# Normalising the softmax probabilities on GpSimd, with the queue entries issued one per unit

## The chip, the cores and the metric

The kernel runs on one core of a Trainium2 chip. Five engines work side by side on it: TensorE (PE) multiplies matrices, VectorE (DVE), ScalarE (ACT) and GpSimd (POOL) work elementwise, and SyncE (SP) issues DMAs. Each has its own instruction stream, and semaphores join them. The metric is the device time of one execution in microseconds. The kernel before was timed three times.

## The reference

A transformer layer in fp32 on 16 batches of 512 tokens of width 256. Its output is x + attention(layernorm(x)) + ffn(layernorm(x)); the ffn is a shared expert plus a mixture of 7 routed experts (top 2, limited capacity). The change lies in the attention and in the queue of the routed tokens:

```
s = einsum('bhid,bhjd->bhij', q * scale, k)        # 16 heads of 64
gm = max(s, axis=-1, keepdims=True)                # over all 512 columns, masked ones too
p = where(causal_mask, 0.0, exp(s - gm))
out = einsum('bhij,bhjd->bhid', p, v) / (sum(p, axis=-1, keepdims=True) + 1e-8)
x + out @ Wo + bo + ...
xe = zeros(...).at[idx, pos_c].set(h[tok], mode='drop')   # tokens entered in the queues of their experts
```

## The kernel before

There are three phases, one after the other, with a barrier between them: the norms with the shared expert (to about 630 us), the attention (to about 2660 us), and the routed experts. The change is in the attention.

The attention takes each batch as 8 pairs of heads, and each pair as 4 **units**. A unit is one block of 128 query rows (qb = 0 to 3) of both heads of a pair; it needs the first (qb + 1) * 128 key columns. So a batch has 32 units, and there are 512 in all. A unit passes the engines in this order:

1. PE `scores`: two heads, two matmuls each, into one of 2 PSUM slots.
2. DVE `maxima` (L1074), then `mask` (L1082): the causal block is added to the diagonal.
3. ACT `exps` (L1182): exp into `probs`, one of 4 slots in SBUF, and the row sums into `den`.
4. DVE `add_eps` (L1087) and `invert` (L1091) on 128 x 2 numbers: the reciprocal sums `rden`.
5. DVE `normalise` (L1097): each head's probabilities times its reciprocal sum, in place.
6. PE `turn` (L992): transposes of `probs` into PSUM; ACT `turned` (L1192) copies them out.
7. PE `values` (L1005), and later the output projection, whose result ACT copies into `part` (L1166) and POOL adds into `ao` (L1266, L1269). Once per batch POOL sends `ao` to the output by an accumulating DMA (L1276).

Each engine has its own function `batch(b, steps)`, which walks through the steps u of a batch; the order of work is written out by hand there. In step u, PE does scores(u+2) and turn(u-1); DVE does maxima and mask of u+2, add_eps, invert and normalise of u+1; ACT does turned(u-1) and exps(u+2). Between them in each step lies one `piece`: a projection of q, k or v for a pair ahead (q at qb = 2, k at qb = 3), or a quarter of the output projection. q and k leave DVE as high and low parts (L1066, L1069), and SP moves them by DMA into stacks (`a_q_stack`, `a_k_stack`) that the first scores of a later pair need. All semaphore waits are on counts.

`over_batches` makes batch 0 straight code, batches 1 to 14 a loop (`Fori`), batch 15 and a tail of 10 steps straight code again. So each engine jumps back 13 times to the head of its loop. In the built program the body of DVE's loop has 277 instructions, that of ACT's 262, of POOL's 60.

POOL also enters the tokens of a batch in the queue in DRAM: `enter(b)` (L1246) at step 10 copies the entries and slots and issues 8 indirect DMAs in a row (L1254), then waits for all of them. After the last batch POOL gathers the first tokens of the routed experts (`gather_first`, L1395; its DMAs carry line L1389).

Of the kernel before, what the change touches and what calls it, by code (L numbers as in the profile page):

```python
# [6 lines left out]
ALU = mybir.AluOpType  # L7
# [6 lines left out]
U32 = mybir.dt.uint32  # L14

P = 128
# [778 lines left out]
def phase_attention(nc, env, ahead):  # L795
# [21 lines left out]
    with ExitStack() as cx:  # L817
# [233 lines left out]
        def _(dve):  # L1051
# [70 lines left out]
            for step in (add_eps, invert, normalise):  # L1122
                step(0, 0)

            def batch(b, steps):
                for u in range(steps):
# [13 lines left out]
                    if summed:  # L1140
                        normalise(b, u + 1)
# [93 lines left out]
        def _(pool):  # L1235
            PER = TOP_K * NB
            entries = env.entry[:].rearrange("p (k t) o -> p k t o", k=TOP_K)
# [8 lines left out]
            def enter(b):  # L1246
# [3 lines left out]
                pool.wait_ge(slots_copied, b * 2 + 2)  # L1250
                pool.sem_inc(turnstile, 1)
                for n in range(PER):
                    k, j = divmod(n, NB)
                    nc.gpsimd.indirect_dma_start(  # L1254
                        out=env.queue_dram, out_offset=bass.IndirectOffsetOnAxis(ap=slot8[:, k, j:j + 1].bitcast(U32), axis=0),
                        in_=entry8[:, k, j, :], in_offset=None, bounds_check=env.SLOTS - 1, oob_is_err=False,
                        compute_op=ALU.bypass).then_inc(scattered, 16)
                pool.wait_ge(scattered, b * (16 * PER) + 16 * PER)

# [18 lines left out]
            def batch(b, steps):  # L1278
                for u in range(steps):
                    kind, g, half = piece_at(u)  # L1280
                    if u == 2 * NB + 2 and has_unit(b, 0):
                        enter(b)
                        if not has_unit(b, UNITS):
                            pool.sem_inc(entered, 1)
                    if kind != "o" or not has_piece(b, u):
                        continue
# [528 lines left out]
```

## Time and profile before

| | |
|---|---|
| times of three runs | 3041.99, 3045.94, 3049.96 us (median 3045.94) |
| span of the profiled execution | 3044.2 us; its own device time is not listed apart from these three, so the span stands 1.7 us under the median |
| busy | PE 2825.1 us (93%), DVE 2072.7 (68%), ACT 1682.7 (55%), POOL 550.5 (18%) |
| DMA moved | 301.87 MB, mean 99 GB/s |

The page of the profile names line, engine, operation and tile of each group of instructions, and what ended the idle time before them. Idle time of an engine that does not bound the kernel costs nothing, so the table says only that PE is the engine to watch; the rows further down say what it waits for. A releaser called "issue" means that the engine waited for nothing that the profile shows.

### The profile page before, as it was taken

To read this page: it belongs to the slowest core of one execution; us is meant where nothing else is said; L and a number is where in the kernel's file an instruction comes from. 1 tells how busy PE (TensorE), PEld (TensorE's weight loads), DVE (VectorE), ACT (ScalarE), POOL (GpSimd) and SP (SyncE) were. 2 spreads that over 40 slices of the span, in tenths; PEclk is the share of its full clock that TensorE was granted. 3 is DMA by queue.
4 is the path that set the end of the run, shared out by engine and by line. 5 is a ranking of instruction groups with operands and counts; after the bars stand their busy time and mean duration, and the time that the engine had idled before them with its cause. 6 is when DMAs were issued, how large, how long until landed. Compare 5 with 4: busy or idle time off the path is not lost. (4 is left out here: it accounts for less than half of the span.)

```text
span 3044.2 us, 52504 instructions
## 1 busy us (share of the span) xinstructions
PE 2825.1 (93%) x17305; PEld 2318.3 (76%) x17305; DVE 2072.7 (68%) x4604; ACT 1682.7 (55%) x3921; POOL 550.5 (18%) x456
## 2 busy tenths in 40 slices
PE   6999999969999999999999999999999999789998
PEld 5888888856777777777777777777777777589997
DVE  6555555457877777787877777777777787554442
ACT  3444444336666666666666666666666666554442
POOL 3211122020102021010110111202101021223332
PEclk9999999989999999999999999999999999999999
DMA  4212222044544445454454454545445444443431
GB/s 158 69 69 76 71 79 71 29 109 99 114 103 111 111 110 118 108 112 108 109 114 107 110 113 103 116 111 110 111 103 114 108 110 109 103 117 72 111 71 20
DMA packets 162830, 301.87 MB, mean 99 GB/s; under 512 B 31279, under 2 KB 86848, under 8 KB 162702
## 3 DMA queue, kind: packets, MB, share of 16 engines
q1 hardware_dynamic: 141422, 281.62, 36.3%
q0 software_dynamic: 21280, 18.89, 4.3%
q8 instruction: 37, 0.61, 0.1%
q14 instruction: 91, 0.75, 0.1%
HBM read 60.23 MB, written 39.06 MB: 33 GB/s over the span
## 5 line engine op out<-in xcount | busy, mean ns | idle before, releaser
L1074 DVE TENSOR_REDUCE a_nmax<-a_s_ps 128x2 f32<-128x1024 f32 x512 | 623.0, 1217 | 220.8 <-PE a_s_ps L982 201.6
L1182 ACT ACTIVATE a_probs<-a_s_ps,a_nmax 128x128 f32<-128x128 f32 (+3 forms) x1024 | 529.6, 525 | 163.0 <-DVE a_s_ps L1082 150.9
L981 PE MATMUL a_s_ps<-a_k_stack,a_q_stack 128*128 128x512 f32 x1024 | 430.4, 420 | 135.6 <-DMA a_k_stack<-a_k_halves 103.6
L1097 DVE TENSOR_SCALAR a_probs<-a_probs,a_rden 128x128 f32<-128x128 f32 (+3 forms) x1024 | 407.4, 440 | 9.2
L982 PE MATMUL a_s_ps<-a_k_stack,a_q_stack 128*128 128x512 f32 x1024 | 404.8, 395 | 0.0
L981 PEld LDWEIGHTS a_s_ps<-a_k_stack,a_q_stack 128*128 128x128 f32 x1024 | 193.7, 189 | 268.2 <-DMA a_k_stack<-a_k_halves 103.5
L1269 POOL TENSOR_TENSOR a_ao<-a_ao,a_part 128x512 f32<-128x512 f32 x96 | 127.5, 1328 | 1333.9 <-ACT a_part L1166 1333.9
L992 PE MATMUL a_pt_ps<-ident,a_probs 128*128 128x128 f32 x2560 | 364.5, 273 | 3.0 <-ACT a_pT L1192 2.9
L992 PEld LDWEIGHTS a_pt_ps<-ident,a_probs 128*128 128x128 f32 x2560 | 311.3, 141 | 73.5 <-issue 4.7
L1192 ACT COPY a_pT<-a_pt_ps 128x256 f32<-128x256 f32 (+3 forms) x256 | 177.4, 693 | 201.8 <-PE a_pt_ps L992 201.8
L960 PE MATMUL a_pj_ps<-a_x_hi,a_w_hi 128*128 128x512 f32 x512 | 226.9, 443 | 14.6 <-DVE a_x_lo L1056 10.2
L1192 ACT COPY pT<-a_pt_ps 128x256 f32<-128x256 f32 (+3 forms) x256 | 177.2, 692 | 105.4 <-PE a_pt_ps L992 105.2
L1082 DVE TENSOR_TENSOR a_s_ps<-a_s_ps,causal 128x256 f32<-128x256 f32 x512 | 223.0, 436 | 0.1
L982 PEld LDWEIGHTS a_s_ps<-a_k_stack,a_q_stack 128*128 128x128 f32 x1024 | 194.2, 190 | 28.5
L452 PE MATMUL n_ab_ps<-n_x_hi,n_w_hi 128*128 128x512 f32 x512 | 205.1, 401 | 4.1 <-DVE n_x_lo L666 3.5
L1182 ACT ACTIVATION_READ_ACCUMULATOR a_probs<-a_s_ps,a_nmax 128x1 f32 x1024 | 206.8, 202 | 0.0
L960 PE MATMUL a_pj_ps<-a_x_hi,a_w_lo 128*128 128x512 f32 x512 | 206.1, 403 | 0.0
L960 PE MATMUL a_pj_ps<-a_x_lo,a_w_hi 128*128 128x512 f32 x512 | 204.5, 399 | 0.0
L452 PE MATMUL n_ab_ps<-n_x_lo,n_w_hi 128*128 128x512 f32 x512 | 200.9, 392 | 0.0
L452 PE MATMUL n_ab_ps<-n_x_hi,n_w_lo 128*128 128x512 f32 x512 | 200.9, 392 | 0.0
L671 DVE TENSOR_TENSOR n_gated<-n_silu,n_ab_ps 128x512 f32<-128x512 f32 x128 | 87.9, 687 | 165.8 <-ACT n_silu L535 164.4
L535 ACT ACTIVATE n_silu<-n_ab_ps 128x512 f32<-128x512 f32 x128 | 76.5, 598 | 199.3 <-PE n_ab_ps L452 199.3
(163 smaller groups left out, 6730.5 us busy)
## 6 DMA issues: line engine op xcount, KB each, us to landing
a_k_stack<-a_k_halves SPq DMA_DIRECT2D x512, 256.0 KB
a_q_stack<-a_q_halves SPq DMA_DIRECT2D x512, 128.0 KB
pT<-in_L_ffn_W SPq DMA_DIRECT2D x14, 1024.0 KB, 6.5
n_x<-in_L_attn_x SPq DMA_DIRECT2D x16, 512.0 KB, 6.4
n_base<-in_L_attn_x SPq DMA_DIRECT2D x16, 512.0 KB, 4.3
xnT_dram<-n_xnT SPq DMA_DIRECT2D x16, 512.0 KB, 5.5
h_dram<-n_h SPq DMA_DIRECT2D x16, 512.0 KB, 5.1
out<-n_base SPq DMA_DIRECT2D x16, 512.0 KB, 2.9
```

The costliest lines, as they stand in the source:

```text
L452: last = nc.tensor.matmul(ab_ps[:, f % 2, m, :], w[:, m, k, f * P:(f + 1) * P], x[:, s, k, :], start=n == 0, stop=n == len(passes) - 1)
L671: nc.vector.tensor_tensor(gated[:, f % 2, :], silu[:, f % 2, :], ab_ps[:, f % 2, 1, :], ALU.mult).then_inc(g_done, 1)
L960: last = nc.tensor.matmul(pj_ps[:], w[:, m, c, r * P:(r + 1) * P], x[:, c, :], start=n == 0, stop=n == len(passes) - 1)
L981: nc.tensor.matmul(s_ps[:, u % S_RING, h, :], lhsT, k_st[:, p % 2, h, 0, :], start=True, stop=False)
L982: last = nc.tensor.matmul(s_ps[:, u % S_RING, h, :], lhsT, k_st[:, p % 2, h, 1, :], start=False, stop=True)
L992: last = nc.tensor.transpose(pt_ps[:, h, k * P:(k + 1) * P], probs[:, u % P_RING, h, k * P:(k + 1) * P], env.ident[:])
L1074: nc.vector.tensor_reduce(nmax[:, u % P_RING, :], s_ps[:, u % S_RING], AX_X, ALU.max, negate=True)\
L1082: nc.vector.tensor_tensor(diagonal, diagonal, env.causal[:], ALU.add).then_inc(masked, 1)
L1097: last = nc.vector.tensor_scalar(pr, pr, rden[:, u % P_RING, h:h + 1], None, ALU.mult)
L1182: last = nc.scalar.activation(probs[:, u % P_RING, h, 0:n], s_ps[:, u % S_RING, h, 0:n], ACT.Exp, bias=nmax[:, u % P_RING, h:h + 1], accum ...
L1192: nc.scalar.copy(pT[p % 2][:, :, 0:qb + 1, qb * P:(qb + 1) * P], src).then_inc(pt_evac, 1)
L1269: nc.gpsimd.tensor_tensor(both, both, part[:, half], ALU.add).then_inc(part_added, 1)
```

## The change

`normalise` moves from DVE's stream to POOL's. The arithmetic is the same: two multiplications per unit, by the per-partition reciprocal sum. POOL waits for `rden_ready`, multiplies, and increments `normed`, on which PE's `turn` waits as before. In step u it now does normalise(u+1) first, then entries if there are any, then its piece of the output sum.

`enter` is split. `copy_entries` (two small copies) comes at step 10 and waits for the entries of the batch before; the eight indirect DMAs come one per step at steps 11 to 18. The wait for them stands a batch later, in the next `copy_entries`, except in the last batch, where it stands at step 21. `add_batch` stays at step 9.

```
-            def normalise(b, u):
-                dve.wait_ge(rden_ready, b * UNITS + (u + 1))
-                for h in range(2):
-                    pr = probs[:, u % P_RING, h, 0:(u % NB + 1) * P]
-                    last = nc.vector.tensor_scalar(pr, pr, rden[:, u % P_RING, h:h + 1], None, ALU.mult)
-                last.then_inc(normed, 1)
...
-                    if summed:
-                        normalise(b, u + 1)
...
+            ENTER_AT = 2 * NB + 3
...
+            def normalise(b, u):
+                pool.wait_ge(rden_ready, b * UNITS + (u + 1))
+                pool.sem_inc(turnstile, 1)
+                for h in range(2):
+                    pr = probs[:, u % P_RING, h, 0:(u % NB + 1) * P]
+                    last = nc.gpsimd.tensor_scalar(pr, pr, rden[:, u % P_RING, h:h + 1], None, ALU.mult)
+                last.then_inc(normed, 1)
+
+            def copy_entries(b):
+
+                pool.wait_ge(scattered, b * (16 * PER))
+                pool.sem_inc(turnstile, 1)
                 nc.gpsimd.tensor_copy(entry8[:], entries[:, :, bass.ds(b * NB, NB)]).then_inc(slots_copied, 1)
                 nc.gpsimd.tensor_copy(slot8[:], slots[:, :, bass.ds(b * NB, NB)]).then_inc(slots_copied, 1)
...
+            normalise(0, 0)
...
-                    if u == 2 * NB + 2 and has_unit(b, 0):
-                        enter(b)
-                        if not has_unit(b, UNITS):
+                    if has_unit(b, u + 1):
+                        normalise(b, u + 1)
+                    if has_unit(b, 0):
+                        if u == ENTER_AT - 1:
+                            copy_entries(b)
+                        if ENTER_AT <= u < ENTER_AT + PER:
+                            enter(b, u - ENTER_AT)
+                        if u == ENTER_AT + PER + 2 and not has_unit(b, UNITS):
+                            pool.wait_ge(scattered, (b + 1) * (16 * PER))
                             pool.sem_inc(entered, 1)
```

In the instruction streams it looks as follows. First VectorE at the head of its loop over the batches, in the kernel before; L1074 is the maxima, L1087 add_eps, L1082 the mask, L1091 the reciprocal, L1097 the normalising:

```order
L907 UNCONDITIONAL_BRANCH
L907 ISA
L1074 TENSOR_REDUCE a_nmax<-a_s_ps 128x2 [waits a_s_done]
L1085 REGISTER_ALU
L1087 TENSOR_SCALAR a_den<-a_den 128x2 [waits a_exp_done]
L1082 TENSOR_TENSOR a_s_ps<-a_s_ps,causal 128x2x128 [waits a_max_done]
L1091 RECIPROCAL a_rden<-a_den 128x2 [waits a_den_step]
L1097 TENSOR_SCALAR a_probs<-a_probs,a_rden 128x256 [waits a_rden_ready]
L1097 TENSOR_SCALAR a_probs<-a_probs,a_rden 128x256
L1073 REGISTER_ALU
L1074 TENSOR_REDUCE a_nmax<-a_s_ps 128x2 [waits a_s_done]
```

The same place in the changed kernel:

```order
L907 UNCONDITIONAL_BRANCH
L907 ISA
L1074 TENSOR_REDUCE a_nmax<-a_s_ps 128x2 [waits a_s_done]
L1085 REGISTER_ALU
L1087 TENSOR_SCALAR a_den<-a_den 128x2 [waits a_exp_done]
L1082 TENSOR_TENSOR a_s_ps<-a_s_ps,causal 128x2x128 [waits a_max_done]
L1091 RECIPROCAL a_rden<-a_den 128x2 [waits a_den_step]
L1073 REGISTER_ALU
L1074 TENSOR_REDUCE a_nmax<-a_s_ps 128x2 [waits a_s_done]
```

The two multiplications of each unit are gone. The body of DVE's loop falls from 277 instructions to 213, and its head lies 66 instructions earlier in the stream, since batch 0 ahead of it has lost its own. The streams of PE, ACT and SP stay as they were.

Now GpSimd inside its loop, at step 9 and the steps after it, in the kernel before (L1269 and L1266 add the output projection, L1276 sends the batch, L1248 and L1249 copy entries, L1254 issues them):

```order
L1269 TENSOR_TENSOR a_ao<-a_ao,a_part 128x512 [waits a_pj_evac,a_part_added]
L1273 REGISTER_ALU
L1276 ISA [waits a_part_added]
L1276 DMA out<-a_ao 128x4x256
L1248 ISA
L1248 COPY a_entry<-entry 128x24
L1249 ISA
L1249 COPY a_slot<-write_slot 128x8
L1250 ISA
L1254 DMA queue_dram<-a_entry,a_slot 5248x3 [waits a_slots_copied]
L1254 DMA queue_dram<-a_entry,a_slot 5248x3 x7
```

The same place in the changed kernel (the lines are shifted: L1275 adds, L1282 sends, L1243 normalises, L1250 and L1251 copy, L1259 issues):

```order
L1275 TENSOR_TENSOR a_ao<-a_ao,a_part 128x512 [waits a_pj_evac,a_part_added]
L1279 REGISTER_ALU
L1282 ISA [waits a_part_added]
L1282 DMA out<-a_ao 128x4x256
L1243 TENSOR_SCALAR a_probs<-a_probs,a_rden 128x512 [waits a_rden_ready]
L1243 TENSOR_SCALAR a_probs<-a_probs,a_rden 128x512
L1248 REGISTER_ALU
L1250 ISA [waits a_scattered]
L1250 COPY a_entry<-entry 128x24
L1251 ISA
L1251 COPY a_slot<-write_slot 128x8
L1239 REGISTER_ALU
```

Behind it one indirect DMA follows each unit's two multiplications, eight times. The body of POOL's loop grows from 60 instructions to 181.

## Rows read from the trace of the kernel before

**Rows 1.** The attention: busy (count) of PE, PEld, DVE, ACT, POOL; PEclk; DMA share; GB/s

```profile
660.00:2660.00 2000.00, 1854.53 (x11214) 1419.46 (x11213) 1534.88 (x3466) 1254.73 (x3206) 306.00 (x306) 0.99 0.48 110
```

**Rows 2.** PE's waits in 660 to 2660: total us, times, longest

```profile
PE a_s_ps L981 <- DMA a_k_stack<-a_k_halves: 101.1, 112, 3.2
PE a_s_ps L981 <- ACT a_probs L1182: 32.0, 17, 2.7
```

**Rows 3.** Normalising alone in that stretch: DVE's busy us

```profile
660.00:2660.00 2000.00, 407.39 (x1024) 0.99 0.48 110
```

**Rows 4.** Groups of DVE there: busy, mean ns, idle before them and its releasers

```profile
L1074 DVE TENSOR_REDUCE a_nmax<-a_s_ps 128x2 f32<-128x1024 f32 x511 | 621.7, 1217 | 212.7 <-PE a_s_ps L982 193.5 <-issue 18.9
...
L1097 DVE TENSOR_SCALAR a_probs<-a_probs,a_rden 128x384 f32<-128x384 f32 x256 | 112.2, 480 | 4.6
...
L1087 DVE TENSOR_SCALAR a_den<-a_den 128x2 f32<-128x2 f32 x512 | 101.5, 198 | 35.7 <-issue 35.1 <-ACT a_probs L1182 0.7
L1069 DVE TENSOR_TENSOR a_k_halves<-a_pj_ps,a_k_halves 128x512 fp32r<-128x512 f32 x127 | 87.8, 691 | 96.3 <-ACT a_k_halves L1174 96.2
```

**Rows 5.** The head of the loop: start, duration, idle before, releaser

```profile
1533.10 0.47 DVE L1097 TENSOR_SCALAR a_probs<-a_probs,a_rden 128x128 f32<-128x128 f32 x2
1533.49 0.68 DVE L1102 TENSOR_TENSOR a_o_lo<-a_ot_ps,a_o_hi 128x512 fp32r<-128x512 f32 x1
1535.59 1.22 DVE L1074 TENSOR_REDUCE a_nmax<-a_s_ps 128x2 f32<-128x1024 f32 x1 [1.42 <-issue]
1539.17 0.17 DVE L1087 TENSOR_SCALAR a_den<-a_den 128x2 f32<-128x2 f32 x1 [2.36 <-issue]
...
1533.66 1.02 ACT L1192 COPY a_pT<-a_pt_ps 128x1024 f32<-128x1024 f32 x1 [0.29 <-PE a_pt_ps L992]
...
1541.07 0.49 PE L981 MATMUL a_s_ps<-a_k_stack,a_q_stack 128*128 128x512 f32 x1 [1.78 <-ACT a_probs L1182]
```

**Rows 6.** PE's first scores of a pair, at four places of the timeline

```profile
921.62 0.79 PE L981 MATMUL a_s_ps<-a_k_stack,a_q_stack 128*128 128x512 f32 x1 [2.44 <-ACT a_probs L1182]
...
1187.13 0.50 PE L981 MATMUL a_s_ps<-a_k_stack,a_q_stack 128*128 128x512 f32 x1 [0.73 <-DMA a_k_stack<-a_k_halves]
...
1278.50 0.50 PE L981 MATMUL a_s_ps<-a_k_stack,a_q_stack 128*128 128x512 f32 x1 [0.74 <-DMA a_k_stack<-a_k_halves]
...
2410.60 0.49 PE L981 MATMUL a_s_ps<-a_k_stack,a_q_stack 128*128 128x512 f32 x1 [1.85 <-ACT a_probs L1182]
```

**Rows 7.** The 4 us after the wait at 1664, columns as in rows 1

```profile
1664.00:1668.00 4.00, 3.60 (x13) 3.00 (x14) 3.96 (x7) 2.94 (x9) 1.28 (x1) 0.70 0.04 17
```

**Rows 8.** Groups of POOL over the whole span, columns as in rows 4

```profile
L1254 POOL DMA_INDIRECT queue_dram<-a_entry,a_slot x128 | 128.0, 1000 | 48.7 <-issue 35.1 <-POOL a_slot L1249 13.6
L1269 POOL TENSOR_TENSOR a_ao<-a_ao,a_part 128x512 f32<-128x512 f32 x96 | 127.5, 1328 | 1333.9 <-ACT a_part L1166 1333.9
...
L1266 POOL COPY a_ao<-a_part 128x512 f32<-128x512 f32 x32 | 19.6, 612 | 294.5 <-ACT a_part L1166 294.5
```

**Rows 9.** A unit with 512 columns: its reciprocals, then its transposes

```profile
1527.66 0.15 DVE L1091 RECIPROCAL a_rden<-a_den 128x2 f32<-128x2 f32 x1
...
1532.59 1.03 PE L992 MATMUL a_pt_ps<-ident,a_probs 128*128 128x128 f32 x8
```

**Rows 10.** DVE and POOL at the same moment, twice

```profile
1541.93 1.28 POOL L1269 TENSOR_TENSOR a_ao<-a_ao,a_part 128x512 f32<-128x512 f32 x1 [4.63 <-ACT a_part L1166]
1542.09 1.67 DVE L1097 TENSOR_SCALAR a_probs<-a_probs,a_rden 128x384 f32<-128x384 f32 x2
...
1569.91 1.27 POOL L1269 TENSOR_TENSOR a_ao<-a_ao,a_part 128x512 f32<-128x512 f32 x1 [1.06 <-ACT a_part L1166]
1570.06 1.15 DVE L1087 TENSOR_SCALAR a_den<-a_den 128x2 f32<-128x2 f32 x1
```

**Rows 11.** The end of the attention: POOL's last gather, its next addition

```profile
2633.89 0.99 POOL L1389 DMA_INDIRECT tokens<-h_dram,queue  x1 [0.30 <-issue]
2644.07 1.28 POOL L1269 TENSOR_TENSOR a_ao<-a_ao,a_part 128x512 f32<-128x512 f32 x1 [9.19 <-ACT a_part L1166]
```

More of the change, by code:

```diff
@@ L1121, in _ @@
             mask(0, 1)
-            for step in (add_eps, invert, normalise):
-                step(0, 0)
+            add_eps(0, 0)
+            invert(0, 0)
             def batch(b, steps):
@@ L1244, in _, with enter @@
                 nc.gpsimd.tensor_tensor(lo, stage(n), hi.bitcast(F32), ALU.subtract).then_inc(w_ready[n], 1)
-            def enter(b):
+            def normalise(b, u):
[8 more added lines that the diff above has]
+                pool.sem_inc(turnstile, 1)
                 nc.gpsimd.tensor_copy(entry8[:], entries[:, :, bass.ds(b * NB, NB)]).then_inc(slots_copied, 1)
                 nc.gpsimd.tensor_copy(slot8[:], slots[:, :, bass.ds(b * NB, NB)]).then_inc(slots_copied, 1)
[L1250 to L1258, printed above, removed]
+            def enter(b, n):
+                if n == 0:
+                    pool.wait_ge(slots_copied, b * 2 + 2)
+                    pool.sem_inc(turnstile, 1)
+                k, j = divmod(n, NB)
+                nc.gpsimd.indirect_dma_start(
+                    out=env.queue_dram, out_offset=bass.IndirectOffsetOnAxis(ap=slot8[:, k, j:j + 1].bitcast(U32), axis=0),
+                    in_=entry8[:, k, j, :], in_offset=None, bounds_check=env.SLOTS - 1, oob_is_err=False,
+                    compute_op=ALU.bypass).then_inc(scattered, 16)
+            normalise(0, 0)
             def add_part(b, g, half, used):
@@ L1280, in batch @@
                     kind, g, half = piece_at(u)
-                    if u == 2 * NB + 2 and has_unit(b, 0):
-                        enter(b)
-                        if not has_unit(b, UNITS):
-                            pool.sem_inc(entered, 1)
-                    if kind != "o" or not has_piece(b, u):
-                        continue
-                    if g == 0 and half == 0 and has_pair(b, -1):
-                        pool.wait_ge(ao_out, b * 16)
-                        pool.sem_inc(turnstile, 1)
-                    add_part(b, g, half, uses_before(b, u))
-                    if g == -1 and half == 1:
+                    if has_unit(b, u + 1):
[7 more added lines that the diff above has]
+                            pool.wait_ge(scattered, (b + 1) * (16 * PER))
+                            pool.sem_inc(entered, 1)
+                    if kind == "o" and has_piece(b, u):
+                        if g == 0 and half == 0 and has_pair(b, -1):
+                            pool.wait_ge(ao_out, b * 16)
+                            pool.sem_inc(turnstile, 1)
+                        add_part(b, g, half, uses_before(b, u))
+                    if u == 2 * NB + 1 and has_pair(b, -1):
                         add_batch(b)
```

## The prediction, made before the changed kernel ran

> **What bounds the kernel now.** I read the attention as one stretch first, then PE's waits in it, then DVE's groups, and last the timeline at the places where PE waits. The stretch shows PE busy 1854.5 of 2000 us, DVE 1534.9, ACT 1254.7, POOL 306.0 [rows 1]. So PE bounds it, and only PE's 145 us of idle time can be won, however much work leaves DVE. Those 145 us have two large owners [rows 2]. 101.1 us in 112 waits are for the DMA that fills the k stack: about 0.8 us at the first scores of nearly every pair. 32.0 us in 17 waits are for ACT's exps.
>
> The DMA wait is out of this change's reach. The DMA starts when DVE has made the low part of k (L1069), and DVE has there waited for ACT's high part: 96.2 us over 127 instructions, 0.76 us each [rows 4]. An earlier DVE waits longer at the same spot.
>
> The wait for the exps comes from the loop over the batches. At its head DVE stops twice with nothing to wait for: 1.42 us before the first maxima and, one instruction later, 2.36 us before add_eps [rows 5]. The groups give 18.9 us and 35.1 us in all under "issue" [rows 4]: 1.45 and 2.70 us for each of 13 jumps back. Behind them the mask, ACT's exps and PE's scores are late, and PE waits 1.78 us [rows 5] to 2.44 us [rows 6] there, where another pair would wait about 0.8 us for the DMA.
>
> **What a loop head costs in all.** From the head at 921.62 to that at 2410.60 are 12 batches: 1488.98 / 12 = 124.08 us. Six pairs free of a head took 1278.50 - 1187.13 = 91.37 us, 15.23 each, so 8 pairs make 121.82 us [rows 6]. A batch has 2.26 us above that. I leave 0.3 us of it to the entries' burst of DMAs (an allowance), and 1.96 us is the head's. That is more than the longer wait alone, since TensorE's clock can drop after it: in the 4 us after the wait at 1664 the granted clock is 0.70, a mix of its two levels of 1.2 and 2.4 GHz, against 0.99 over the attention [rows 7, 1].
>
> **The change, part by part.**
>
> *DVE loses normalise.* 1024 instructions, 407.4 us [rows 3]. In an ordinary pair this hides behind PE and is worth nothing. At the head of the loop it decides. The multiplication just ahead of the jump (two of 128 columns, about 0.39 us of DVE's time) is gone [rows 5], so DVE arrives that much earlier: 13 x 0.39 = 5 us, if the stops stay. But I expect the stops to go. They are bound to a place in the code and not to jumping as such: the second always stands between the same two instructions (all of the 35.1 us lie in the one group of add_eps [rows 4]), and ACT makes the same jump back, with a body of 262 instructions against DVE's 277, and starts its first copy after the usual 0.29 us on PE [rows 5]. The change takes 64 instructions out of DVE's body and moves its head 66 forward, away from the place. Without stops the mask is ready about 3.8 us earlier, more than PE's wait, and PE is left with the DMA wait of any pair. Gain: 13 x 1.96 = 25.5 us. The bounds are 0 (the stops stay and something eats the 0.39) and 13 x 2.26 = 29 us. I take 25.
>
> The Trainium skill, in Runtime: NRT & Kernel Launch, Instruction fetch mechanics, says that an engine other than PE holds two blocks of 256 instructions, fetched in sequence, and that a taken branch out of these blocks waits for a fetch. By that rule a body of 277 can lie over three blocks and stop twice, while one of 213 lies over at most two and need not stop at all; the sum would be the same 25 us. No row here shows the size of a block.
>
> *POOL gains normalise.* The trace has no such instruction on POOL. Its nearest rows are a copy of 512 columns at 612 ns and an addition of 512 at 1328 ns [rows 8], so 1.2 to 2.6 ns per column. A multiplication by a per-partition number reads one large input, as the copy does, and I take 1.2. A pair has 2 x (128 + 256 + 384 + 512) = 2560 columns: 3.1 us of POOL's time (6.6 us at the addition's rate) in 15.2 us. POOL has 306 us of work in 2000 now, so it stays free. What counts is the delay. A unit of 512 columns has its reciprocals at 1527.81 and PE turns it at 1532.59: 4.78 us for 1.2 us of work (2.7 at the dear rate) [rows 9]. Cost: 0. Even with an addition (1.33) and an entry (1.0 + 0.3) ahead in the queue of the engine, 1.2 + 1.33 + 1.3 = 3.8 us fit into 4.78.
>
> *The two engines hold each other.* Two multiplications of 384 columns on DVE took 1.67 us while POOL added, where the mean of two is 0.96; and the tiny add_eps took 1.15 instead of 0.17 us, until POOL's addition ended [rows 4, 5, 10]. So after the change add_eps can be held by a multiplication on POOL. The Trainium skill, in SBUF — State Buffer, Who interferes with whom, calls this an exclusive lock on a shared port pair, kept for a whole instruction, between GpSimd and those DVE operations that use two ports or two SBUF inputs; the maxima and the mask, which read PSUM, would be free of it. By it moving work from DVE to GpSimd helps less than the busy times say. Here the next add_eps comes a step later (15.2 / 4 = 3.8 us) than the reciprocals that start POOL's work of 0.3 to 2.7 us, so it rarely meets it, and a hit of about 1 us is hidden: DVE idles 193.5 us for PE's scores in this stretch [rows 4]. Cost: 0, bounds -1 to +10 us.
>
> *Entries one per unit.* The same 8 DMAs of 1.0 us and two copies per batch [rows 8]. They follow the multiplications in POOL's stream; a unit's multiplications wait at most 1.3 us for one. The wait a batch later is long fulfilled. Cost 0, bounds -4 (13 bursts of 0.3) to +4.
>
> *The end.* The six gathers ended at 2634.88 while POOL was free, 9.2 us ahead of its next addition [rows 11]. Now they come behind the last normalise, so that addition can slip by what six gathers take, 6 x (1.0 + 0.3) = 8 us, less the slack until the part buffers are needed again (there are two). In the last pairs, which have no projections of q and k, DVE's time counts and a microsecond is won. Net 0, bounds -2 to +8.
>
> **Sum.** 3044.2 - 25 + 0 + 0 + 0 = 3019.2 us on the profiled span. That span is 1.7 us under the median of the runs, so against 3045.9 I say 3021 us, 0.8% faster. Its own range is 3013 to 3029.
>
> **Rivals.**
>
> *B, the stops stay or move along.* If stopping belongs to the jump, DVE still loses 1.4 + 2.4 us after it. Then only the 0.39 us count: 3045.9 - 5 = 3041 us. For it: 13 of 13 jumps stop, with nothing else in sight. Against it: ACT's jump.
>
> *C, slower: POOL's multiplication is dear.* It decides at 4.78 us / 1024 columns = 4.7 ns per column, where the unit of 512 columns comes late for PE's transposes. At twice the addition's rate, 5.2 ns, it takes 5.3 us and PE loses 0.54 us per pair: 128 x 0.54 = +69 us, less the 25 of the loop: 3045.9 + 44 = 3090 us. For it: the trace has no price. Against it: the dearest row with 512 columns is 1328 ns, half of what is needed. The Trainium skill, in GPSIMD Engine Reference, Engine selection, advises against elementwise work there, about twice slower with two inputs and near line rate with one; that stays below this point.
>
> *D, the stops go but POOL gives half back.* Held add_eps instructions, entries inside the k stack's DMAs and the later gathers near their upper bounds: (10 + 4 + 8) x 2/3 = +15: 3036 us.
>
> **How the numbers follow.** Forecast 0.60, B 0.18, C 0.10, D 0.12. The median is forecast from the likeliest: 3021. A measurement here can tell 0.3% (9.1 us, under 3036.8) from no change. The forecast is faster but for a sliver (0.59), B is mostly the same (0.05 faster, 0.13 same), D lies on the line (0.05, 0.06, 0.01 slower), C is slower (0.09, 0.01 same): faster 0.69, same 0.21, slower 0.10. The range that holds 8 in 10 takes in the forecast, D and most of B: 3012 to 3043.
>
> **What would show it.** Right: at the loop's head no "issue" idle before DVE's maxima and add_eps; PE's waits for ACT's exps fall from 32 us to under 8; its waits for the k stack grow to about 110 us (13 more of 0.8); a batch takes 122 us; PE's clock does not drop after a head; POOL's 512-column multiplication shows 0.6 to 0.7 us; PE never waits for POOL at its transposes. Wrong: the 1.4 and 2.4 us are still there (B), PE waits on L992 for POOL (C), or add_eps has a mean well above 198 ns with PE waiting for ACT inside the batch (D).

## The result, and the profile after

The changed kernel takes 3037.58 us (median of 5 runs, 3037.30 to 3040.82); the kernel before, timed with it on the same chip, takes 3049.96 us (5 runs, 3041.99 to 3051.76). The ratio is 0.9969, with a 95% interval of 0.9956 to 0.9982. The change makes the kernel 0.3% faster: the sign is certain, but it is 0.3% and not the 0.8% of the forecast. On the profiled span it is 3044.2 to 3039.2, or 5 us won where 25 were forecast. The medians differ by 12.4 us: the profiled execution of the changed kernel was the slowest of its five (3040.82 us), so the traces below show the loss somewhat larger than the median has it. Two further executions of e1, an experiment below, ran at a granted clock of 0.71 and 0.56 and took 3683 and 4642 us; they are left out of its figures.

PE's waits in the attention, from 660 to 2660 us, changed kernel (total us, times, longest):

```profile
PE a_s_ps L981 <- DMA a_k_stack<-a_k_halves: 114.7, 112, 3.3
PE a_pt_ps L992 <- POOL a_probs L1243: 12.8, 19, 2.2
PE a_s_ps L981 <- ACT a_probs L1173: 2.2, 1, 2.2
```

The 32.0 us for exps [rows 2] are 2.2. The wait for the k stack has grown from 101.1 to 114.7 us, and there is a new wait of 12.8 us for POOL. The groups of DVE there (busy, mean ns, idle before them and its releasers):

```profile
L1074 DVE TENSOR_REDUCE a_nmax<-a_s_ps 128x2 f32<-128x1024 f32 x511 | 623.6, 1220 | 541.6 <-PE a_s_ps L982 541.6
L1082 DVE TENSOR_TENSOR a_s_ps<-a_s_ps,causal 128x256 f32<-128x256 f32 x511 | 234.6, 459 | 0.0
L1087 DVE TENSOR_SCALAR a_den<-a_den 128x2 f32<-128x2 f32 x512 | 110.1, 215 | 6.5 <-ACT a_probs L1173 6.4
```

No "issue" is left in them, where 18.9 and 35.1 us stood [rows 4]. add_eps has a mean of 215 ns instead of 198. POOL's multiplications by length, in the same stretch:

```profile
L1243 POOL TENSOR_SCALAR a_probs<-a_probs,a_rden 128x512 f32<-128x512 f32 x256 | 406.2, 1630 | 168.3 <-DVE a_rden L1091 168.2
L1243 POOL TENSOR_SCALAR a_probs<-a_probs,a_rden 128x384 f32<-128x384 f32 x256 | 315.7, 1247 | 84.6 <-DVE a_rden L1091 84.2
L1243 POOL TENSOR_SCALAR a_probs<-a_probs,a_rden 128x256 f32<-128x256 f32 x256 | 233.8, 923 | 242.8 <-DVE a_rden L1091 242.8
L1243 POOL TENSOR_SCALAR a_probs<-a_probs,a_rden 128x128 f32<-128x128 f32 x256 | 159.1, 664 | 53.5 <-DVE a_rden L1091 52.0
```

From 128 to 512 columns it grows by (1630 - 664) / 384 = 2.5 ns per column. A pair needs 2 x (664 + 923 + 1247 + 1630) = 8.9 us of POOL, against 3.1 us in the forecast and 6.6 at its dear rate.

**Where the 20 us between forecast and result are.** ACT's copy of a turned block of 1024 columns comes once per pair of heads, so the distance between two such copies is the length of a pair. Two of them in the changed kernel's timeline:

```profile
1576.94 1.01 ACT L1183 COPY pT<-a_pt_ps 128x1024 f32<-128x1024 f32 x1 [0.30 <-PE a_pt_ps L992]
1592.46 1.01 ACT L1183 COPY a_pT<-a_pt_ps 128x1024 f32<-128x1024 f32 x1 [0.29 <-PE a_pt_ps L992]
```

The third pair of this batch takes 15.52 us, for instance. The table holds the mean lengths, in us, over the batches 1 to 13, whose last pair holds the jump back (pairs 6 and 7 are added up, since DVE's step for the next batch's x shifts time from one to the other). In most of the runs pair 4 of batch 1 is an odd one, 0.6 to 2.5 us longer than any other fourth pair of the same run, so the last column has pair 4 without that batch. The names of the runs are those of the next section.

| kernel | pair 1 | 2 | 3 | 4 | 5 | 6+7 | 8, the head | batch | 4, batches 2 to 13 |
|---|---|---|---|---|---|---|---|---|---|
| before | 15.20 | 15.29 | 15.48 | 15.34 | 15.19 | 30.45 | 17.21 | 124.16 | 15.27 |
| changed | 15.20 | 15.39 | 15.70 | 15.96 | 15.21 | 30.46 | 15.21 | 123.14 | 15.79 |
| e1, before + 8 instructions | 15.26 | 15.28 | 15.45 | 15.25 | 15.21 | 30.46 | 15.23 | 122.13 | 15.25 |
| e3, before + entries spread | 15.22 | 15.26 | 15.29 | 15.34 | 15.22 | 30.45 | 17.12 | 123.90 | 15.28 |
| e4, changed, other units | 15.18 | 15.41 | 15.65 | 15.32 | 15.21 | 31.64 | 15.20 | 123.60 | 15.26 |
| e5, e1 + paced entries | 15.26 | 15.27 | 15.33 | 15.52 | 15.21 | 30.47 | 15.23 | 122.29 | 15.46 |
| e7, changed, entries moved | 15.26 | 15.40 | 15.53 | 15.35 | 15.25 | 30.44 | 15.22 | 122.44 | 15.29 |
| e13, changed, output DMA early | 15.20 | 15.35 | 15.35 | 15.82 | 15.22 | 30.46 | 15.22 | 122.63 | 15.77 |
| e8, both of these | 15.27 | 15.36 | 15.18 | 15.47 | 15.25 | 30.43 | 15.23 | 122.19 | 15.28 |

From before to changed, the heads give 13 x 1.99 = 25.9 us. The other pairs of those batches take 12.6 us back, 11.0 of them in pairs 3 and 4. Batch 0 takes 2.5 us more, batch 14 takes 0.9, batch 15 takes 2.6, the end behind the last pair takes 2.9 (from the last such copy to PE's first transposes of the next phase: 24.7 us before, 27.6 after), and the start gives 0.8: -25.9 + 12.6 + 2.5 + 0.9 + 2.6 + 2.9 - 0.8 = -5.2, the 5.0 of the spans.

**What the clock has in these sums.** TensorE's granted clock stands at its upper level of 2.4 GHz nearly all the time and falls to the lower, 1.2 GHz, for a few microseconds at some places. Stretches of the changed kernel (columns as in rows 1), and behind them two of the kernel before:

```profile
797.40:800.80 3.40, 3.40 (x11) 2.74 (x11) 1.76 (x4) 0.58 (x1) 0.69 (x1) 0.50 0.00 0
862.30:865.70 3.40, 3.40 (x11) 2.50 (x9) 1.75 (x4) 0.58 (x1) 2.43 (x3) 0.50 0.01 0
2633.80:2640.60 6.80, 6.12 (x26) 5.04 (x26) 0.00 (x0) 2.18 (x3) 4.91 (x6) 0.50 0.56 202
```

```profile
921.50:924.90 3.40, 3.29 (x10) 2.72 (x11) 3.36 (x7) 2.50 (x7) 1.27 (x1) 0.50 0.00 0
2641.90:2648.70 6.80, 5.38 (x40) 3.72 (x38) 0.09 (x1) 2.75 (x4) 2.55 (x2) 1.00 0.38 151
```

In the kernel before, the clock falls behind 5 of the 13 heads (at 921.5, 1047.8, 1665.6, 1914.8 and 2164.0), each time as a wait of PE for the exps, of 1.8 to 2.5 us, ends or just after it. These five pairs take 18.3 us in the mean and the other eight 16.5, and 3.4 us at half the clock are 1.7 us of work, so 8 to 9 of the 25.9 us are the clock's (an estimate). In the changed kernel it falls behind none of the 13. It falls there in the last pair of batch 0, which takes 18.48 us against 16.63 before; in pair 4 of batch 1, after PE had waited 2.05 us for the k stack (18.05 us against 16.08); and, for twice as long, from the last pair's copy on (27.6 us against 24.7). These three places are 6.7 of the 20.7 us that the rest gives back. They are not in every execution: the traces of e7 and e13 have no fall in batch 1.

The places in the pairs are these. PE's first scores of pairs 3 and 4, in the changed kernel:

```profile
1583.63 0.50 PE L981 MATMUL a_s_ps<-a_k_stack,a_q_stack 128*128 128x512 f32 x1 [1.06 <-DMA a_k_stack<-a_k_halves]
1599.48 0.47 PE L981 MATMUL a_s_ps<-a_k_stack,a_q_stack 128*128 128x512 f32 x1 [1.40 <-DMA a_k_stack<-a_k_halves]
```

POOL ahead of them:

```profile
1569.09 1.28 POOL L1275 TENSOR_TENSOR a_ao<-a_ao,a_part 128x512 f32<-128x512 f32 x1
1571.15 1.43 POOL L1282 DMA_DIRECT2D out<-a_ao  x1 [0.78 <-DVE a_rden L1091]
1572.08 3.67 POOL L1243 TENSOR_SCALAR a_probs<-a_probs,a_rden 128x512 f32<-128x512 f32 x2
...
1577.34 1.10 POOL L1259 DMA_INDIRECT queue_dram<-a_entry,a_slot  x1 [0.18 <-issue]
...
1581.03 1.05 POOL L1259 DMA_INDIRECT queue_dram<-a_entry,a_slot  x1 [0.17 <-issue]
```

DVE makes the low part of k from 1575.76 to 1576.45, and the k stack's DMAs follow and end what PE waits for until 1583.63. The output DMA of 512 KB is issued at 1571.15, 5.8 us ahead of the copy at 1576.94; before it was 8.5 us ahead, since no multiplication stood in front of it. Two entries fall inside the k stack's DMAs, and two more inside those of the next pair. (In the kernel before, the burst's last entries fall inside those of the third pair too, and it takes 15.48 us where its neighbours take 15.2 to 15.3.) The experiments take these two apart.

### The profile page after: what moved, and what is told of

The parts are those of the page before. It is cut to its first block and busy times, and to the rows that moved or that the text cites. A ratio compares the mean times of both kernels' runs of the same rounds, so it can differ in the third digit from the quotient of the medians.

```text
span 3039.2 us, 53368 instructions
## 1 busy us (share of the span) xinstructions
PE 2826.5 (93%) x17305; PEld 2315.4 (76%) x17305; DVE 1720.8 (57%) x3580; ACT 1664.5 (55%) x3921; POOL 1645.5 (54%) x1480
## 5 line engine op out<-in xcount | busy, mean ns | idle before, releaser
L1243 POOL TENSOR_SCALAR a_probs<-a_probs,a_rden 128x128 f32<-128x128 f32 (+3 forms) x1024 | 1110.3, 1116 | 549.1 <-DVE a_rden L1091 547.1
L1074 DVE TENSOR_REDUCE a_nmax<-a_s_ps 128x2 f32<-128x1024 f32 x512 | 624.8, 1220 | 549.7 <-PE a_s_ps L982 549.7
L992 PE MATMUL a_pt_ps<-ident,a_probs 128*128 128x128 f32 x2560 | 365.8, 274 | 13.3 <-POOL a_probs L1243 12.8
L1082 DVE TENSOR_TENSOR a_s_ps<-a_s_ps,causal 128x256 f32<-128x256 f32 x512 | 235.0, 459 | 0.1
L767 POOL TENSOR_TENSOR n_z<-n_z,n_g 128x1024 f32<-128x1024 f32 x16 | 38.4, 2398 | 318.5 <-DVE n_z L651 318.5
L1742 POOL DMA_INDIRECT out<-e_y_sb,queue x42 | 67.9, 1617 | 211.6 <-ACT e_y_sb L1633 182.5
```

What stands on the lines that cost most here:

```text
L992: last = nc.tensor.transpose(pt_ps[:, h, k * P:(k + 1) * P], probs[:, u % P_RING, h, k * P:(k + 1) * P], env.ident[:])
L1074: nc.vector.tensor_reduce(nmax[:, u % P_RING, :], s_ps[:, u % S_RING], AX_X, ALU.max, negate=True)\
L1082: nc.vector.tensor_tensor(diagonal, diagonal, env.causal[:], ALU.add).then_inc(masked, 1)
L1243: last = nc.gpsimd.tensor_scalar(pr, pr, rden[:, u % P_RING, h:h + 1], None, ALU.mult)
```

## The experiments

Unless it is said otherwise, each was executed five times or more, beside the kernel before on the same chip. The kernel before had medians of 3044.82 to 3049.96 us on these occasions, so ratios are compared.

**e1: DVE's loop moved on by eight instructions.**

```diff
+            for _ in range(8):
+                dve.sem_inc(turnstile, 1)
             over_batches(dve, batch)
```

> The kernel before, with eight increments of an unused semaphore on DVE just ahead of the attention's first batch; nothing else is changed. They run once and move DVE's loop over the batches eight instructions on. Place theory (DVE's stops at the loop head belong to where the loop lies in DVE's stream): both stops go, PE's waits for the exps fall from 32.0 us to under 5, the pair at the head takes 15.2 us instead of 16.2 to 18.5, and the span falls by the 26 us that the heads had above other pairs: about 3018, so faster than the kernel with normalise on POOL (3039) too. Body theory (the stops come from the length or the content of the body, or from the jump itself): no change, 3044, with 1.4 and 2.4 us of issue idle before the first maxima and add_eps as before.

Measured: 3022.19 us (median of four), ratio 0.9915 (0.9901 to 0.9930), span 3022.7. The two groups that had stopped (columns as in rows 4):

```profile
L1074 DVE TENSOR_REDUCE a_nmax<-a_s_ps 128x2 f32<-128x1024 f32 x511 | 621.9, 1217 | 200.8 <-PE a_s_ps L982 200.3 <-issue 0.3
L1087 DVE TENSOR_SCALAR a_den<-a_den 128x2 f32<-128x2 f32 x512 | 111.2, 217 | 0.7 <-ACT a_probs L1185 0.7
```

The stops are gone and the head pair is as long as any other, with normalise still on DVE and the same body. The body theory falls. This kernel is faster than both, by eight instructions that do nothing.

**e10: the same, by 256 instructions** (one execution).

> The kernel before with 256 increments of an unused semaphore ahead of DVE's first batch instead of eight. Theory (what counts is where the loop lies in the stream, and that repeats after 256 instructions): the stops of 1.4 and 2.4 us are back at every head, PE waits 32 us for exps, a batch takes 124.1 us, the span is 3044 us and what 256 increments cost once, if DVE is late there (0 to 15 us). Rival (any move of the loop, or the increments themselves, take the stops away): 3023 us.

Measured: 3073.18 us, span 3071.6. A batch takes 124.24 us and a head 17.29. The increments cost 24 us once, ahead of batch 0 (one issue idle of 23.96 us before DVE's maxima), which is more than the 15 allowed for. The head at 938:

```profile
936.54 0.69 DVE L1102 TENSOR_TENSOR a_o_lo<-a_ot_ps,a_o_hi 128x512 fp32r<-128x512 f32 x1
938.92 1.23 DVE L1074 TENSOR_REDUCE a_nmax<-a_s_ps 128x2 f32<-128x1024 f32 x1 [1.69 <-issue]
943.12 0.17 DVE L1087 TENSOR_SCALAR a_den<-a_den 128x2 f32<-128x2 f32 x1 [2.98 <-issue]
```

Both stops are back between the same instructions. So it is neither moving as such nor the increments: the place counts, and a move by 256 instructions leaves it the same.

**e2: the old place and length of the loop given back to the changed kernel**, with two increments ahead of DVE's first batch and two in each unit:

```diff
                 for u in range(steps):
                     p, qb = divmod(u, NB)
+                    dve.sem_inc(turnstile, 1)
+                    dve.sem_inc(turnstile, 1)
...
+            for _ in range(2):
+                dve.sem_inc(turnstile, 1)
             over_batches(dve, batch)
```

> The changed kernel (normalise on POOL), with two increments of an unused semaphore ahead of DVE's first batch and two more in each of a batch's 32 units. DVE's loop gets back the head (instruction 724) and the length (277) that it had before, without normalise in it. Place theory: the two stops of 1.4 and 2.4 us are back, except that DVE reaches the head about 0.4 us earlier than in the kernel before; heads cost 13 x 1.6 to 2.0 us, so the span rises from 3039 to 3060 to 3065, above the kernel before. Rival (taking normalise out of DVE's stream is what freed the heads, because DVE now comes early): no stops, or stops hidden, 3039 to 3042.

Measured: 3096.55 us, ratio 1.0156 (1.0142 to 1.0171), span 3098.3.

```profile
1557.07 1.22 DVE L1074 TENSOR_REDUCE a_nmax<-a_s_ps 128x2 f32<-128x1024 f32 x1 [5.41 <-issue]
1558.21 0.16 DVE L1087 TENSOR_SCALAR a_den<-a_den 128x2 f32<-128x2 f32 x1
```

The stops are back without normalise, so removing it from DVE's stream does not free the heads by itself. The loss is larger than expected: all the stopping is now ahead of the maxima, 5.4 to 6.3 us at a time, and none ahead of add_eps, where in the kernel before the maxima ran between the two stops. A unit's two increments stand ahead of its maxima; that they have pushed the maxima past the place of the second stop fits this, but was not tested apart. A head takes 18.8 to 20.7 us, and behind each of the 13 the granted clock falls to 0.50.

One more reading ties these together: the queue named instruction (packets, MB, share), from 660 to 2660. It has 80 packets in the kernel before and 17 in the changed one. In the runs e1, e2 and e10, in this order:

```profile
q14 instruction: 15, 0.12, 0.0%
```

```profile
q14 instruction: 81, 0.66, 0.1%
```

```profile
q14 instruction: 80, 0.66, 0.1%
```

(80 - 15) / 13 heads = 5 packets for each jump back. From 1533 to 1542, where DVE of the kernel before stops twice [rows 5], the queue has three of them:

```profile
q14 instruction: 3, 0.02, 0.8%
```

In e1 and in the changed kernel it has none from 1515 to 1545, a stretch with a jump back in both. So where DVE stops, instructions are being loaded. Which packet belongs to which engine the rows do not say. The Trainium skill, in Runtime: NRT & Kernel Launch, Instruction fetch mechanics, says that the fetch goes in blocks of 256 instructions, two of them held, and that a taken branch to a place outside them waits; the period of 256 in e10 agrees.

**e3: the entries spread, normalise left on DVE.**

> The kernel before with one part of the change alone: the eight queue entries of a batch are issued one per unit and waited for a batch later; normalise stays on DVE, and DVE's stream is that of before. Theory that the entries cost (an entry's DMA running beside the k stack's DMAs makes them land later): the two pairs with entries take 15.65 and 15.78 us where they took 15.5 and 15.3, about +0.6 us per batch, span 3044 + 8 to 10 = 3053. Rival (what the changed kernel gave back comes from POOL's multiplications, in x_lo's batch step and in held DVE instructions): no change, 3044, pairs as before.

Measured: 3045.67 us, ratio 0.9993 (0.9985 to 1.0002). This is not the test it was meant to be. With no multiplications in between, POOL had nothing to pace it and issued six of the eight in a row, from 5.8 us ahead of the pair's end to 1.1 us behind, and two much later. It shows only that this order costs nothing.

**e5: the entries paced**, on top of e1:

```diff
                         if ENTER_AT <= u < ENTER_AT + PER:
+                            pool.wait_ge(normed, b * UNITS + (u + 2))
+                            pool.sem_inc(turnstile, 1)
                             enter(b, u - ENTER_AT)
```

> Normalise on DVE as before, with the eight increments ahead of DVE's first batch that take its stops away (3023 us), and the eight entries of a batch held to one per unit: each waits until that unit's probabilities are normalised, so POOL issues them where the changed kernel does. (In the spread run without such a wait POOL had issued six of the eight in a row, so it was no test of spreading.) Theory E (an entry's DMA while the k stack's is on the way makes it land later, whoever normalises): the third and fourth pair after a head take together 31.2 to 31.6 us where they take 30.7, PE's mean wait for the k stack in the fourth grows from 0.65 to 1.2 us or more, the whole gets 7 to 12 us slower: 3030 to 3035. Theory N (it takes POOL's multiplications): 3023, same.

Measured: 3025.51 us, ratio 0.9926 (0.9912 to 0.9939), 3 us above e1, with intervals that overlap. Pair 4 takes 15.46 instead of 15.25 us (batches 2 to 13), pair 3 is no longer than in e1, and a batch takes 0.16 us more. So entries at nearly the changed kernel's times do cost something without POOL's multiplications, but 0.16 us per batch and not 0.6. Theory E is right in direction and several times too large.

**e6: e1 with its burst split**, four entries behind the output DMA, four in the next pair.

> The kernel before with the eight increments (3023 us), and its burst of eight entries split: four right behind the batch's output DMA as before, four in the next pair, once the low part of q is made; in both cases ahead of the k stack's DMA. Theory E: PE's mean wait for the k stack in the third pair falls from 1.00 to 0.85 us, a batch from 122.1 to 121.9: 3020, about 3 us under the kernel with the increments alone, at the edge of what can be measured. Theory N: 3023, the same.

Measured: 3023.21 us, ratio 0.9917 (0.9904 to 0.9931), the same as e1. Over batches 2 to 13, pair 3 fell from 15.41 to 15.21 us and pair 4 rose from 15.25 to 15.52: the cost moved along with the second four. They did not all go out ahead of the k stack's DMAs as intended; the last followed their issue by about 0.8 us.

**e4: the changed kernel with the entries in units 1 and 2 of a pair.**

```diff
+            WINDOW = [13, 14, 17, 18, 21, 22, 25, 26]
...
-                        if ENTER_AT <= u < ENTER_AT + PER:
+                        if has_unit(b, UNITS):
+                            if u in WINDOW:
+                                enter(b, WINDOW.index(u))
+                        elif ENTER_AT <= u < ENTER_AT + PER:
                             enter(b, u - ENTER_AT)
```

> The changed kernel with the eight entries of a batch issued only in the units with number 1 and 2 of a pair of heads (13, 14, 17, 18, 21, 22, 25, 26), in all batches but the last; the units 3 and 0, in which the k stack's DMAs are on the way, have none. Theory that entries beside the k stack's DMAs cost 0.6 us per batch: that is won back, 3039 - 6 to 9 = 3030 to 3033, and no wait of PE for the k stack is above 1.1 us. Rival (what was given back is POOL's multiplications): 3039, same.

Measured: 3045.08 us, ratio 0.9993 (0.9984 to 1.0002), slower than the changed kernel. Pair 4 fell from 15.79 to 15.26 (batches 2 to 13) as expected, but pairs 6 and 7 grew by 1.2 us. PE's waits:

```profile
PE a_s_ps L981 <- DMA a_k_stack<-a_k_halves: 101.5, 112, 3.3
PE a_pt_ps L992 <- POOL a_probs L1244: 31.8, 19, 2.2
```

That stretch is the one in which DVE makes x_lo. Its 1.99 us delay the maxima, the exps and so the reciprocals of the unit of 384 columns, and behind its multiplications POOL had an entry (1.03 us), an addition (1.30 us) and only then the unit of 512 columns (3.11 us), for which PE waited 1.73 us. The slack of 4.78 us [rows 9] holds for ordinary pairs and not for this one.

**e7: the same with the entries kept out of that stretch**, in units 13, 14, 14, 17, 18, 18, 29, 30.

> The changed kernel with the entries of a batch in the units 13, 14, 14, 17, 18, 18, 29 and 30: outside the k stack's DMAs, and none in the pair in which DVE makes x_lo, where the first choice of units made PE wait 2.0 us for POOL. Theory E: the fourth pair takes 15.3 us instead of 15.96 and the sixth and seventh stay at 30.46 together: 15 x 0.6 = 9 us, so 3030. Theory N: 3039 as the changed kernel.

Measured: 3031.55 us, ratio 0.9952 (0.9938 to 0.9966). Pair 4 takes 15.29 (batches 2 to 13), pairs 6 and 7 stay at 30.44, and PE's wait for the k stack falls to 106.8 us. A batch takes 0.70 us less than in the changed kernel, 0.66 without batch 1.

**e13: the changed kernel with only the output DMA moved**, ahead of the tenth unit's normalise (four executions).

```diff
-                    if has_unit(b, u + 1):
+                    if has_unit(b, u + 1) and u != 2 * NB + 1:
                         normalise(b, u + 1)
...
                         add_batch(b)
+                    if has_unit(b, u + 1) and u == 2 * NB + 1:
+                        normalise(b, u + 1)
```

> The changed kernel with the output DMA of a batch issued ahead of the tenth unit's normalise; the entries stay one per unit where the change put them. If the two causes add, the third pair falls by 0.3 us and the batch from 123.1 to 122.8: about 4 us of the 13 that moving both won, 3033. If they are one cause (the output DMA pushes the rest late), most of the 13 us go: 3026.

Measured: 3031.00 us, ratio 0.9957 (0.9941 to 0.9974). Its first scores of pairs 3 and 4, in the same batch as above:

```profile
1579.56 0.50 PE L981 MATMUL a_s_ps<-a_k_stack,a_q_stack 128*128 128x512 f32 x1 [0.85 <-DMA a_k_stack<-a_k_halves]
1595.46 0.47 PE L981 MATMUL a_s_ps<-a_k_stack,a_q_stack 128*128 128x512 f32 x1 [1.42 <-DMA a_k_stack<-a_k_halves]
```

Against 1.06 and 1.40 us in the changed kernel, pair 3 is cured and pair 4 is not. The DMA now goes out 8.2 us ahead of the pair's end. A batch takes 0.51 us less, 0.36 without batch 1.

**e8: e7 and e13 together.**

> As the run before this one (entries in units 13, 14, 14, 17, 18, 18, 29, 30), and in the tenth unit POOL adds the last part and issues the batch's output DMA ahead of normalise instead of behind it. Theory (in the changed kernel this DMA of 512 KB goes out 2.7 us later than before, runs into the k stack's and costs the third pair 0.25 to 0.4 us): the DMA is issued 8.2 us instead of 5.8 us ahead of the pair's end, the third pair takes 15.3 instead of 15.65: 15 x 0.35 = 5 us, 3025. Rival (that delay is not what makes the third pair longer, or the later normalise costs as much): 3030, no gain over the run before.

Measured: 3024.28 us, ratio 0.9919 (0.9906 to 0.9933), with pair 3 at 15.18 and pair 4 at 15.28 (batches 2 to 13; the 15.47 of all is one pair of 17.85 us in batch 1, where the clock falls). The two are separate causes and add up: over batches 2 to 13 a batch falls by 0.66 us with one, 0.36 with the other and 1.02 with both. The output DMA costs pair 3 0.32 us with the entries in their old places (15.68 to 15.36) and without them (15.50 to 15.18). The entries cost pair 3 0.18 us, with the DMA late (15.68 to 15.50) and early (15.36 to 15.18), and pair 4 0.50. (Each alone moves the ratio by less than the intervals tell apart; both together move it from 0.9969 to 0.9919.) With these two repairs the moved normalise is as good as e1, and no better.

**e14 and e15: which of a pair's two entries does it** (one execution each). Both are the changed kernel.

> The changed kernel with the entries in units 12, 13, 14, 14, 16, 17, 18, 18: one of each pair's falls 4 us into the k stack's DMAs, none at their start. Late theory (an entry late in the k stack's DMAs delays them): the fourth pair is as long as in the changed kernel, 15.8 us. Early theory (the one at their start does it): 15.3 us.

> The changed kernel with the entries in units 11, 13, 14, 14, 15, 17, 18, 18: one of each pair's falls at the start of the k stack's DMAs, none 4 us into them. Late theory: the fourth pair takes 15.3 us. Early theory: 15.8 us, as in the changed kernel.

Measured: 3033.86 and 3033.77 us. Pair 4 takes 15.31 us with the entry 4 us into the k stack's DMAs alone and 15.43 us with the one at their start alone, against 15.79 with both (means over batches 2 to 13). e7, with neither, has 15.29. Both theories miss: in pair 4 neither entry costs 0.5 us alone; the two together do.

**e11: POOL multiplies by a constant** (one execution; this kernel leaves out the division by the row sums).

> The changed kernel, but POOL multiplies the probabilities by the constant 0.5 and not by the reciprocal of each row (so the division is left out). Theory (POOL's multiplication pays for the scalar that it reads per partition): 512 columns take about 0.7 us as a copy does, not 1.63, and the 12.8 us that PE waits for POOL go. Rival (it is the arithmetic on POOL that takes 2.5 ns per column): 1.6 us as now, and 3039 us.

Measured: 3021.81 us, span 3020.2.

```profile
L1243 POOL TENSOR_SCALAR a_probs<-a_probs 128x512 f32<-128x512 f32 x256 | 386.2, 1559 | 187.2 <-DVE a_rden L1091 187.2
...
L1243 POOL TENSOR_SCALAR a_probs<-a_probs 128x128 f32<-128x128 f32 x256 | 135.0, 560 | 64.9 <-DVE a_rden L1091 63.8
```

The scalar read per partition costs 0.07 to 0.10 us an instruction; the 2.6 ns per column stay without it, and the theory falls. But the rival's 3039 us does too. PE's waits for POOL fell from 12.8 to 4.2 us, pair 4 takes 15.00 us, and most of what had been given back is gone, though the entries inside the k stack's DMAs go out within 0.6 us of where they did and the output DMA 0.3 us earlier. The mean of add_eps is 199 ns again. The operands are other numbers too. Why so little decides so much was not found; so that these entries delay pair 4 is shown by moving them, but not how they do it.

**e12: normalise on POOL with the old burst** (one execution).

> The changed kernel with the other half of the change undone: POOL normalises, but the eight entries are issued in a burst and waited for on the spot, as before. Theory: the burst (8 x 1.3 us) and its landing (2 us) hold up the multiplications behind it, 12.5 us against 4.8 us in which a normalised unit may be late: PE waits 7 to 9 us for POOL in every batch, 3039 + 110 to 140 = 3150 to 3180 us. Rival (POOL catches up before PE needs it): 3040.

Measured: 3210.62 us, span 3209.0.

```profile
PE a_pt_ps L992 <- POOL a_probs L1243: 163.8, 31, 10.5
PE a_s_ps L981 <- DMA a_k_stack<-a_k_halves: 80.4, 90, 3.3
```

PE waits 10.5 us for POOL in each batch and the third pair takes 27 us. The cost, 173 us, is above the 110 to 140 expected. Each stay of 10.5 us is longer than the 7 to 9 expected, and POOL's multiplication had used part of the 4.8 us (3.3 us for a unit of 512 columns). So the two halves of the change belong together: the burst and its wait, harmless while POOL only added, cannot stay on the engine that normalises.

**e9: e8 with the last six units of all normalised on DVE.**

> The kernel of the run with the early output DMA and the entries in units 13, 14, 14, 17, 18, 18, 29, 30 (3024 us), and the last six units of the last batch are normalised on DVE again. Theory: at the end of the attention, where pairs have no projections, POOL's multiplications and the gathers behind them are what PE waits for (1.2, 0.9 and 2.2 us in the changed kernel): the last two pairs fall from 13.9 and 9.7 us to 12.9 and 9.4, the gathers go earlier, and the median falls by 2 to 4 us to 3021. Rival: DVE's order there costs as much, 3024.

Measured: 3023.63 us, ratio 0.9918 (0.9904 to 0.9932), the same as e8. PE's waits for POOL fell from 12.9 to 8.5 us, but of the last two pairs the first fell from 13.92 to 13.25 us and the second rose from 9.68 to 10.18.

## Why the prediction was right and wrong

The forecast's one gain came; what failed are terms that it put at 0, the entries above all, and one that it did not have.

**Right: the loop heads.** They gave 25.9 us against 25, in the predicted way: no issue idle, PE's waits for exps at 2.2 us, 15.2 us for the head pair, and no fall of the clock behind a head. e1 and e10 show the reason given, the place of the loop in DVE's stream, and e2 brings the stops back with normalise gone. Rival B is out. The 0.39 us of the multiplication ahead of the jump play no part, and the shorter body was not needed: in e1 the body is as long as before. So the gain is that of code that lies elsewhere, and not of work taken off DVE.

**Right in effect, wrong in size: POOL's multiplication.** The step "I take 1.2" ns per column failed: it is 2.5 ns plus 0.34 us an instruction, and 1630 ns for 512 columns are 3.2 ns per column, beyond the forecast's dear rate of 2.6. For 384 columns it is 1247 ns, where DVE took 480 [rows 4]. With it the queue of multiplication, addition and entry takes 3.3 + 1.33 + 1.3 = 5.9 us and not 3.8, and no longer fits into the 4.78. It was named there as hidden up to 4.7 ns, and PE indeed waits for it only 12.8 us, of which 0.5 per batch is in the pair with x_lo (pairs 6 and 7 are no longer for it, 30.46) and 4.3 us at the end. "PE never waits for POOL" is wrong. Rival C is out.

**Wrong, and the largest: "Entries one per unit. Cost 0, bounds -4 to +4."** The step looked at the entries as work in POOL's stream and at the DMAs only as a count. It did not ask what else is on the way when they go out. Moving them alone won 0.66 to 0.70 us per batch (e7), about 10 us in all. The burst in the kernel before had cost some 3 us of its own (pair 3 falls from 15.41 to 15.21 us from e1 to e6), so the net is about 7 where the bound was 4, an estimate. How they delay the k stack stays open (e11).

**Wrong: what is queued behind a moved step on its new engine.** The change puts a multiplication ahead of the batch's output DMA, which goes out 2.7 us later. The prediction had the additions and the entries behind the multiplications, and not this DMA. Moving it back alone won 0.36 to 0.51 us per batch (e13). Both together brought the median from 3037.58 to 3024.28 us (e8), 13 of the 15 us between the changed kernel and e1. PE's wait for the k stack was to grow to "about 110" and took 114.7; with both repairs it is 103.3 (e8), so 11.4 us of it belong to these two.

**Right as to the path: "The two engines hold each other. Cost: 0".** add_eps grew by 17 ns and the mask by 23 ns in the mean, 8.6 and 12.0 us of DVE's busy time, and PE's waits for exps inside a batch did not come. In e8 both are as long (216 and 460 ns) and the time is that of e1, so they cost nothing that can be measured. That the mask grew is against the prediction, which had it free of the hold. One hold was not foreseen, x_lo:

```profile
L1056 DVE TENSOR_TENSOR a_x_lo<-tokens,a_x_hi 128x1024 fp32r<-128x1024 f32 x15 | 30.2, 2011 | 35.1 <-ACT a_x_hi L1148 35.1
```

It took 1225 ns before. It cost nothing until e4 put an entry behind it.

**Wrong: the end, "Net 0".** 2.6 us in batch 15 and 2.9 behind it. PE waits 1.21, 0.85 and 2.20 us for POOL there:

```profile
2622.99 1.09 PE L992 MATMUL a_pt_ps<-ident,a_probs 128*128 128x128 f32 x8 [1.21 <-POOL a_probs L1243]
...
2632.67 1.09 PE L992 MATMUL a_pt_ps<-ident,a_probs 128*128 128x128 f32 x8 [2.20 <-POOL a_probs L1243]
```

In pairs without projections the slack of [rows 9] is gone. The 5.5 us fall into three parts. Of the 2.6 in batch 15, 1.2 lie in its pairs 3 and 4, where the entries and the output DMA are, and 1.45 in its last two pairs (12.84 and 9.34 us before, 13.96 and 9.67 after). The 2.9 behind go with the clock: after the waits above it is granted at 0.50 from 2633.8 to 2640.6, where the kernel before has 1.00, and ACT waits up to 3.02 instead of 1.79 us for PE's part of the output projection. e9 took 4.4 us of PE's waits for POOL away and was not faster than e8, so how much of this POOL's multiplications cost is not shown.

Rival D had the size, 3036 against 3037.6. That is partly luck: of its three terms, two had a part, the entries (about 7 us, where it had 4 x 2/3) and the end; the held add_eps had none that can be seen, and the output DMA was missing from it.

So 0.8% became 0.3% by the terms set at 0: of the 20.7 us given back on the profiled spans, 13.0 lie in pairs 3 and 4 of the 16 batches, where the entries and the output DMA are, about 2 of them with the fall of the clock in batch 1. Two of these terms had bounds that reach mostly upward (+10, +8), and the forecast took 0 for each.

## What to carry to other kernels

A stop of a fixed length behind a backward jump, at the same instruction each time, can be a matter of where the loop lies in the engine's stream: move it by a few idle instructions before moving work off the engine. When a step goes to another engine, list what stands behind it in the new queue, DMA issues above all, and look at which transfers they will then meet. Slack measured in an ordinary stretch has to be measured again in the odd ones, the step for the next batch and the end.

## What the runs showed of the hardware that was not expected

- Eight idle instructions in front of a loop changed 3046.65 to 3022.19 us, and 256 brought back 124.2 us per batch. Where DVE stops only once, it stops for 5.4 to 6.3 us (e2), against 1.4 to 1.6 and 2.3 to 3.3 us apart in the kernel before.
- An elementwise multiplication of 512 fp32 columns on POOL takes 1630 ns, 1559 with a constant factor. A copy of 512 took 612 [rows 8], so having one input is not enough for the copy's rate.
- One entry inside the k stack's DMAs adds 0.02 to 0.14 us to pair 4, two add 0.5 us (e14, e15 and the changed kernel, all with POOL multiplying), and with POOL idle between them 0.2 us (e5). The same two add 0.18 us to pair 3. The rows do not tell why.
- A wait of PE of about 2 us can cost twice: behind some of them the granted clock falls to 0.50 for 3.4 us, and pairs with such a fall take 18.3 us in the mean where those without take 16.5.
